# 18 expert tiles and four loose places of any expert, mixing in four half rounds, other places for the last layer's weights

### Which function is being tuned?

```python
x = x + L0(x, cond_8)   # base linear + LoRA of 8 experts, each weighted by cond_8
x = x + L1(x, cond_8)   # MoE, softmax of cond_8, top 2 of 8 experts per sample, + shared MLP
x = x + L2(x, cond_8)   # per-sample matrix: sum_g cond_8[b,g] * weight[g] * mask, + bias
x = x + L3(x, cond_8)   # MLP of the argmax expert per sample
...
# L1, expert and shared MLP (H = 128, I = 512)
g = x @ gate_w; u = x @ up_w; out = (gelu(g) * u) @ down_w
...
# L3 (H = 256), weights and biases gathered by sample
hidden = silu(x @ W_up.T + b_up) * (x @ W_gate.T + b_gate); out = hidden @ W_down.T + b_down
```

### Which lines change?

The 22 tiles become 18. Whatever an expert has beyond its share of tiles goes to four loose places, of any expert, one sample each. For these the weights of four experts are fetched again from DRAM into free space, and TensorE computes the four places together with tokens as the stationary operand (32 columns per place); the result is transposed twice and added to x2. Its steps stand after pairs 2, 3, 4 and 5. VectorE's tables get a longer chain of small operations, and VectorE also takes over the product with the mask from GpSimd. The mixing rounds move to tiles 1 to 4. The operations of L0 are put in another order. SyncE fetches the expert weights after the mask, the four loose weight blocks once the tables are there, all 32 biases at once, and the first part of L3's weights only after the mixing; the parts' homes in the arena change places.

```diff
-N1 = (B * TOP_K + E * (GB - 1)) // GB
+N1 = 18
 S1 = N1 * GB
+SA = S1 + GB
...
-MIX = 1
+MIX_AT = (1, 2, 3, 4)
+LOOSE = 2
...
-            home, at = (arena, b) if b < B // 2 else (late_w3, b - B // 2)
+            home, at = (arena, (b + B // 4) % (B // 2)) if b < B // 2 else (late_w3, b - B // 2)
...
-            sp.dma_start(lead[:, 0:HT + P], lead_d[:, 0:HT + P]).then_inc(in_x[0], 16)
+            sp.dma_start(lead[:, 0:HT + 2 * P], lead_d[:, 0:HT + 2 * P]).then_inc(in_x[0], 16)
             sp.dma_start(cst[:], cst_d).then_inc(in_cst, 16)
-            sp.dma_start(lead[:, HT + P:], lead_d[:, HT + P:]).then_inc(in_x[1], 16)
             sp.dma_start(small[:], small_d).then_inc(in_small, 16)
+            sp.dma_start(lead[:, HT + 2 * P:], lead_d[:, HT + 2 * P:]).then_inc(in_x[1], 16)
             sp.dma_start(shw[:], shared_d).then_inc(in_sh, 16)
-            for e in range(2):
-                sp.dma_start(exw[:, e, :], expert_d[e]).then_inc(in_ex[e], 16)
             sp.dma_start(lm, l2w_d).then_inc(in_l2, 16)
             sp.dma_start(mask, mask_d).then_inc(in_l2, 16)
-            for e in range(2, E):
+            for e in range(E):
                 sp.dma_start(exw[:, e, :], expert_d[e]).then_inc(in_ex[e], 16)
             sp.dma_start(wide[:], wide_d).then_inc(in_wide, 16)
...
-            sp.wait_ge(tab3_ready, 1)
-            e = experts3(0)
-            load_weights(0, e)
             for n in range(E):
                 sp.wait_ge(in_ex[n], 16)
                 sp.sem_inc(ex_there, 1)
-            load_biases(0, e)
+            sp.wait_ge(tabs_ready, TABLES)
+            loose = registers(sp, "loose", GB)
+            for n, e in enumerate(load(sp, loose, tab_e[0:1, N1:N1 + GB], EXPERT)):
+                sp.dma_start(wl[:, n, :], expert_d[ds(e, 1)].rearrange("o p n -> p (o n)")).then_inc(in_loose, 16)
+            sp.wait_ge(tab3_ready, 1)
+            for part in range(4):
+                load_biases(part, experts3(part))
             write_planes(0)
-            e = experts3(1)
-            load_biases(1, e)
             read_planes(0)
             write_planes(1)
-            e = experts3(2)
-            load_biases(2, e)
             read_planes(1)
             sp.wait_ge(mix_done, 2 * GB)
+            load_weights(0, experts3(0))
             e = experts3(1)
+            sp.wait_ge(yl_done, 1)
             load_weights(1, e)
-            e = experts3(3)
-            load_biases(3, e)
-            for part in range(2, 4):
-                e = experts3(part)
-                if part == 3:
-                    for u in range(2):
-                        sp.wait_ge(wg_ready[u], N1 // 2)
-                        sp.wait_ge(wu_ready[u], N1 // 2)
-                        sp.wait_ge(wd_ready[u], N1 // 2)
-                else:
-                    for u in range(2):
-                        tiles = (LAST_USE[GB - 1] - u) // 2 + 1
-                        sp.wait_ge(wg_ready[u], tiles)
-                        sp.wait_ge(wu_ready[u], tiles)
-                        sp.wait_ge(wd_ready[u], tiles)
-                load_weights(part, e)
+            e = experts3(2)
+            for u in range(2):
+                sp.wait_ge(wg_ready[u], N1 // 2)
+                sp.wait_ge(wu_ready[u], N1 // 2)
+                sp.wait_ge(wd_ready[u], N1 // 2)
+            load_weights(2, e)
+            load_weights(3, experts3(3))
...
-            pool.wait_ge(in_l2, 16 * 2)
-            for c in range(2):
-                cols = slice(c * 512, (c + 1) * 512)
-                nc.gpsimd.tensor_tensor(lm[:, cols], lm[:, cols], mask[:, cols], ALU.mult).then_inc(masked, 1)
...
+            loose = registers(pool, "loose", GB)
+            for j, off in enumerate(load(pool, loose, tab_off[0:1, S1:SA], TOKEN[0:GB])):
+                nc.gpsimd.tensor_copy(xl[:, j * S:(j + 1) * S], x1[:, ds(off, S)]).then_inc(xl_ready, 1)
...
+                if i == LOOSE + 1:
+                    act.wait_ge(gl_done, 1)
+                    nc.scalar.activation(gll, pm[0][:], ACT.Gelu_apprx_tanh).then_inc(gll_ready, 1)
+                if i == LOOSE + 2:
+                    act.wait_ge(htl_done, 1)
+                    nc.scalar.copy(htl, pm[0][:]).then_inc(htl_ready, 1)
+                if i == LOOSE + 3:
+                    act.wait_ge(yl_done, 1)
+                    nc.scalar.copy(yl, pm[1][:, 0:P]).then_inc(yl_ready, 1)
...
+            scale_lora(0)
+            scale_lora(1)
+            dve.wait_ge(exp_done, 1)
+            link(V.tensor_scalar(den[:], ex[:], 1.0, None, ALU.add))
+            link(V.reciprocal(wa[:], den[:]))
+            link(V.tensor_tensor(wb[:], ex[:], wa[:], ALU.mult))
+            first_residual(0)
+            link(V.tensor_scalar(wtmp[:], second[:], wb[:, 0:1], None, ALU.mult))
+            link(V.scalar_tensor_tensor(wd[:], first[:], wa[:, 0:1], wtmp[:], ALU.mult, ALU.add))
+            first_residual(1)
...
             shared_mult(0)
+            mask_half(0)
             dve.wait_ge(rank_done, 1)
             V.tensor_copy(tab_3[:], pm[0][0:1, FIRST:FIRST + B]).then_inc(tab3_ready, 1)
             link(V.tensor_copy(cnt[:], pm[0][0:B, COUNT:COUNT + E]))
             link(V.tensor_tensor(ctmp[:], cnt[:].unsqueeze(2).broadcast_to([B, E, NK]),
                                  k("thr").unsqueeze(1).broadcast_to([B, E, NK]), ALU.is_gt))
-            link(V.tensor_reduce(nt[:], ctmp[:], AX, ALU.add))
-            link(V.tensor_tensor(cumt[:], nt[:].unsqueeze(1).broadcast_to([B, E, E]),
-                                 k("cum").rearrange("p (e f) -> p e f", f=E), ALU.mult))
+            link(V.tensor_reduce(full[:], ctmp[:], AX, ALU.add))
+            V.tensor_reduce(fsum[:], full[:], AX, ALU.add).then_inc(chain, 1)
+            links[0] += 1
+            link(V.scalar_tensor_tensor(rest[:], full[:], -float(GB), cnt[:], ALU.mult, ALU.add))
+            link(V.scalar_tensor_tensor(key[:], rest[:], float(E), k("neg_e"), ALU.mult, ALU.add))
+            link(V.tensor_tensor(above[:], key[:].unsqueeze(1).broadcast_to([B, E, E]),
+                                 key[:].unsqueeze(2).broadcast_to([B, E, E]), ALU.is_gt))
+            link(V.tensor_reduce(order[:], above[:], AX, ALU.add))
+            shared_mult(1)
+            link(V.tensor_scalar(extra[:], order[:], fsum[:, 0:1], float(N1), ALU.add, ALU.is_lt))
+            link(V.tensor_tensor(parts[:, 0, :], full[:], extra[:], ALU.add))
+            link(V.scalar_tensor_tensor(rest[:], parts[:, 0, :], -float(GB), cnt[:], ALU.mult, ALU.add))
+            link(V.tensor_scalar(parts[:, 1, :], rest[:], 0.0, None, ALU.max))
+            link(V.tensor_tensor(cumt[:], parts[:].unsqueeze(2).broadcast_to([B, 2, E, E]),
+                                 k("cum").rearrange("p (e f) -> p e f", f=E).unsqueeze(1).broadcast_to([B, 2, E, E]),
+                                 ALU.mult))
             link(V.tensor_reduce(cum[:], cumt[:], AX, ALU.add))
-            shared_mult(1)
-            link(V.tensor_tensor(st[:], cum[:], nt[:], ALU.subtract))
-            link(V.scalar_tensor_tensor(st4[:], st[:], float(GB), pm[0][0:B, RANK:RANK + E], ALU.mult, ALU.add))
-            link(V.scalar_tensor_tensor(pos[:], st4[:], 1.0, sel[:], ALU.add, ALU.mult))
-            link(V.tensor_tensor(eq[:], pos[:].unsqueeze(1).broadcast_to([B, S1, E]),
-                                 k("slot").unsqueeze(2).broadcast_to([B, S1, E]), ALU.is_equal))
             shared_mult(2)
+            rank = pm[0][0:B, RANK:RANK + E]
+            V.tensor_tensor(shift[:], rank, cnt[:], ALU.subtract).then_inc(chain, 1)
+            links[0] += 1
+            link(V.scalar_tensor_tensor(late[:], parts[:, 0, :], -float(GB), rank, ALU.mult, ALU.add))
+            V.scalar_tensor_tensor(at_tile[:], cum[:, 0, :], float(GB), late[:], ALU.mult, ALU.add).then_inc(chain, 1)
+            links[0] += 1
+            link(V.scalar_tensor_tensor(at_loose[:], cum[:, 1, :], float(S1), shift[:], ALU.add, ALU.add))
+            link(V.tensor_tensor(shift[:], at_loose[:], at_tile[:], ALU.subtract))
+            link(V.scalar_tensor_tensor(shift[:], late[:], 0.0, shift[:], ALU.is_ge, ALU.mult))
+            link(V.tensor_tensor(shift[:], shift[:], at_tile[:], ALU.add))
+            link(V.scalar_tensor_tensor(pos[:], shift[:], 1.0, sel[:], ALU.add, ALU.mult))
+            link(V.tensor_tensor(eq[:], pos[:].unsqueeze(1).broadcast_to([B, SA, E]),
+                                 k("slot").unsqueeze(2).broadcast_to([B, SA, E]), ALU.is_equal))
             link(V.tensor_reduce(mt[:], eq[:], AX, ALU.add))
             V.tensor_tensor(mb[:], mt[:], k("blk"), ALU.mult).then_inc(mb_ready, 1)
...
+            mask_half(1)
+            loose = registers(dve, "loose", GB)
+            def add_loose(offs):
+                dve.wait_ge(ytl_done, 1)
+                for u in range(2):
+                    dve.wait_ge(y_added[u], (LOOSE + 4) * GB)
+                for j in range(GB):
+                    past(dve, loose_added, j)
```

(165 more changed lines are left out.)

### Where does the old version spend its time?

One profiled execution on the slowest core, in us unless ns is written; L12 is line 12 of the kernel. 1 busy time (PEld: TensorE's weight loads), 2 busy tenths in 40 slices (PEclk: granted clock), 3 DMA queues, 4 the chain that ended last, 5 costly groups with the idle time before them and its releaser, 6 DMA issues.

```text
span 121.0 us, 3306 instructions
## 1 busy us (share of the span) xinstructions
PE 115.4 (95%) x948; PEld 82.8 (68%) x948; DVE 79.1 (65%) x230; ACT 56.1 (46%) x104; POOL 22.1 (18%) x104
## 2 busy tenths in 40 slices
PE   6999999999999999999999999999999979999962
PEld 4333444343999969698897999999999532445431
DVE  1553599966438677687868676676665545877650
ACT  4400311116476656646474586766764261342530
POOL 3000080013222222222120332222220032121000
PEclk9999999999999999999999999999999999999998
DMA  3999999999990000019458996899999999993011
GB/s 99 317 394 417 427 428 422 421 412 410 388 202 28 5 0 5 0 27 226 131 162 194 181 363 196 180 181 325 399 367 239 342 409 415 411 402 118 22 49 43
DMA packets 14450, 29.53 MB, mean 244 GB/s; under 512 B 1728, under 2 KB 7008, under 8 KB 14432
## 3 DMA queue, kind: packets, MB, share of 16 engines
q1 hardware_dynamic: 14432, 29.31, 73.0%
HBM read 26.68 MB, written 2.62 MB: 242 GB/s over the span
## 4 chain that ended last, share of the span: by engine, by line
PE 94%; DVE 2%; issue 1%; ACT 1%; DVEq 0%; ACTq 0%
PE pg L772 17%; PE py L787 17%; PE pu L778 16%; PE pg L858 7%; PE pg L741 5%; PE py L751 5%; PE pu L744 5%; PE pm L813 3%; PE pg L719 3%; PE py L875 3%; PE pu L715 2%; PE pu L866 2%; PE pm L844 2%; PE py L732 2%; PE py L721 1%; PE pm L850 1%
## 5 line engine op out<-in xcount | busy, mean ns | idle before, releaser
L412 ACT COPY wt<-expert_sb 128x512 f32 x44 | 26.8, 619 | 14.3 <-PE pu L778 8.5
L374 POOL COPY xg<-x 128x32 f32 x88 | 14.7, 213 | 56.2 <-PE pu L778 46.9
L772 PEld LDWEIGHTS pg<-xg,wt 128*128 128x128 f32 x176 | 21.5, 192 | 3.8 <-issue 3.8
L772 PE MATMUL pg<-xg,wt 128*128 128x128 f32 x176 | 23.6, 277 | 0.0
L787 PE MATMUL py<-hb,wt 128*128 128x128 f32 x176 | 23.4, 276 | 0.0
L778 PE MATMUL pu<-xg,wt 128*128 128x128 f32 x176 | 23.3, 275 | 0.0
L605 DVE TENSOR_TENSOR hb<-pu,gl 128x512 f32<-128x512 f32 x22 | 15.2, 692 | 10.6 <-PE pu L778 7.2
L787 PEld LDWEIGHTS py<-hb,wt 128*128 128x128 f32 x176 | 21.4, 192 | 0.2
L778 PEld LDWEIGHTS pu<-xg,wt 128*128 128x128 f32 x176 | 21.4, 192 | 0.0
L620 DVE SCALAR_TENSOR_TENSOR x<-py,wslot,x 128x32 f32 x88 | 16.0, 245 | 8.3 <-PE py L787 7.0
L425 ACT ACTIVATE gl<-pg 128x512 f32<-128x512 f32 x22 | 13.1, 598 | 10.5 <-PE pg L772 10.3
(11 more groups left out here) (110 smaller groups left out, 102.9 us busy)
## 6 DMA issues: line engine op xcount, KB each, us to landing
expert_sb<-expert_dram SPq DMA_DIRECT2D x8, 768.0 KB, 13.3
arena<-l3w_dram SPq DMA_DIRECT2D x16, 384.0 KB, 11.8
expert_sb<-l3w_dram SPq DMA_DIRECT2D x16, 384.0 KB, 10.5
b<-l3b_dram SPq DMA_DIRECT2D x32, 80.0 KB, 5.1
mix_dram<-arena SPq DMA_DIRECT2D x16, 128.0 KB, 3.9
wmix<-mix_dram SPq DMA_DIRECT2D x4, 512.0 KB, 7.1
shared_sb<-shared_dram SPq DMA_DIRECT2D x1, 768.0 KB, 6.4
arena<-l2w_dram SPq DMA_DIRECT2D x1, 512.0 KB, 9.3
```

Source lines behind the costliest of these rows:

```text
L374: nc.gpsimd.tensor_copy(xg[u][:, j * S:(j + 1) * S], x1[:, ds(offs[u * GB + j], S)]).then_inc(xg_ready[u], 1)
L412: return nc.scalar.copy(wt[u][:, lo:lo + I1], exw[:, ds(e, 1), lo:lo + I1].rearrange("p o n -> p (o n)"))
L772: last = mm(pg[u][:, c * TT:(c + 1) * TT], wt[u][:, c * P:(c + 1) * P], xg[u][:], start=True, stop=True)
```

### How fast was the old version?

| | |
|---|---|
| time, median of 3 runs (lowest to highest) | 122.74 us (122.14 to 123.1) |
| profiled execution: its own time / its span | 122.83 us / 121.0 us |
| TensorE busy | 115.4 us (95%) |
| VectorE busy | 79.1 us (65%) |
| ScalarE busy | 56.1 us (46%) |
| GpSimd busy | 22.1 us (18%) |
| DMA | 29.53 MB, 244 GB/s over the span |
| mean granted TensorE clock | 0.996 |
| chain that ended last | TensorE 94%, VectorE 2% of the span |

### What did the forecast say?

The prediction took TensorE, busy 95% of the span, to bound the kernel. Its terms, 122.7 - 10.7 + 4.5 + 1.0 + 2.2, gave 119.7 us; it said 119.5 us, range 117.3 to 122.0 us.

### Faster or slower?

Change in run time: -3.0%.

| | before | after |
|---|---|---|
| time, median of 4 runs (lowest to highest) | 122.75 us (122.14 to 123.1) | 118.75 us (118.46 to 119.42) |
| profiled execution: its own time / its span | 122.83 / 121.0 us | 118.57 / 116.3 us |
| TensorE busy | 115.4 us (95%) | 108.1 us (93%) |
| VectorE busy | 79.1 us | 75.1 us |
| DMA | 29.53 MB, 244 GB/s | 32.64 MB, 281 GB/s |

The ratio is 0.970 (95% interval 0.966 to 0.973): 4.0 us less.

What follows compares the result with a forecast made beforehand.

Steps and rivals of the forecast that it cites:

- the four tiles fewer: TensorE's chain of tiles: a tile follows the one before at 2.68 us, so dropping four takes off 10.7 us.
- The loose places' work: TensorE's added steps between tiles: 4.5 us with switches, plus 1 us for waits of denser mixing and handing over between engines.
- The products: Loose places on TensorE: gate and up sets 2.0 us, down product 1 us, taken from the last layer's form.
- the five transposes: Transposes for the loose places: claimed to add about 1 us.
- The delay of the first tile: Start of the tiles, 30.69 us before: some 2.2 us later, as VectorE's longer table chain makes TensorE wait.
- VectorE's own sum: Table chain during the shared MLP: about 14 more operations of some 0.2 us, mask product 0.7 us, less about 1.5 us.
- the 1.5 us: VectorE's table chain: about this much given back by smaller tables and a GpSimd no longer working beside it.
- The last layer's weights should still come in time: Last stage: two last parts issued at the tiles' end; before, 16 transfers went out 87.89 to 99.66 us, seventh group 112 us.

### Why the prediction came out right in its time, and which steps missed

The main cause of the measured 4.0 us is the four tiles fewer: 22 tiles put back into the changed kernel cost 9.8 us (128.59 us against 118.75), and between the first tile and the last stage 10.7 us, which is 4 x 2.68. The prediction had that term as 10.7 us. It gave 119.5 us; the time is 118.75. But the terms behind it were off in both directions, so that it came this near is in part luck.

- **The loose places' work**, put at 4.5 us and 1 us of waits, was 4.7 us: 3.4 us of TensorE's steps, 0.4 us of slower gates behind them, and 0.9 us while VectorE, busy with the loose sums, was late with a tile's weights. The products, taken from the last layer's of the same form, came out near (2.9 us for 3); the five transposes, put at 1 us, took 0.55. With the loose work left out the tiles' stage was 4.7 us shorter. (With this input the experts' samples fill 18 tiles exactly, so the loose places were spare and the time is paid for other inputs.)
- **The delay of the first tile**, put at 2.2 us, was 0.5 us in the changed kernel's trace, and 1.2 us in the trace of the kernel with the first weights fetched early, where the tables and the loose work are the same (31.78 us; 1.0 us of it a wait for the input). This term was mis-sized, in the step from VectorE to TensorE. VectorE's own sum, 14 more operations at about 0.2 us and 0.7 us for half of the mask product, less 1.5 us, gives 2.0; from its first multiplication of the shared MLP to the complete tables it took 1.7 us more. Of the 1.5 us the smaller tables gave 0.4 (four operations at 0.1 each), and 1.1 came from three operations that before stood beside GpSimd's mask product (L365) and took 1.65 us from the first to the end of the last, where three of their kind now take 0.5. But the reordered first layer let VectorE's first multiplication of the shared MLP begin at 13.14 us instead of 13.74, which paid for the mask product, so the tables were complete only 1.1 us later (26.81 us against 25.74). And TensorE did not pass that on in full: it waited 0.9 us, once, and had itself won 0.5 us in the first layer. Timelines of GpSimd and VectorE before, then VectorE's after:

```profile
13.74 0.69 DVE L541 TENSOR_TENSOR hb<-pu,gl 128x512 f32<-128x512 f32 x1 [1.35 <-PE pu L744]
...
15.34 2.51 POOL L365 TENSOR_TENSOR arena<-arena 128x512 f32<-128x512 f32 x2 [13.60 <-DMA arena<-mask_dram]
...
16.21 0.42 DVE L556 TENSOR_TENSOR st<-cum,nt 32x8 f32<-32x8 f32 x1
16.67 0.15 DVE L557 SCALAR_TENSOR_TENSOR st<-st,pm 32x8 f32<-32x8 f32 x1
16.85 1.01 DVE L558 SCALAR_TENSOR_TENSOR pos<-st,sel 32x8 f32<-32x8 f32 x1
...
25.58 0.16 DVE L586 CAST tab_a<-ec 1x20 int32<-1x20 f32 x1
```

```profile
13.14 0.69 DVE L559 TENSOR_TENSOR hb<-pu,gl 128x512 f32<-128x512 f32 x1 [0.97 <-PE pu L828]
...
19.59 0.15 DVE L603 TENSOR_TENSOR shift<-shift,at_tile 32x8 f32<-32x8 f32 x1
19.78 0.15 DVE L604 SCALAR_TENSOR_TENSOR pos<-shift,sel 32x8 f32<-32x8 f32 x1
...
26.65 0.16 DVE L635 CAST tab_a<-ec 1x16 int32<-1x16 f32 x1
```

  The same product of 8 columns (pos) took 1.01 us beside GpSimd and 0.15 us without it, and the one of the three that reads PSUM (pm) was not slowed. Each of the two slow ones ended within 0.01 us of one of GpSimd's two instructions of 1.28 us (16.62 and 17.85 us). The Trainium skill, page GPSIMD Engine Reference, section Specifications, says that GpSimd's SBUF interfaces are shared with VectorE and contend with VectorE instructions that have two SBUF inputs; the three rows agree. Moving the mask product back was not tried, so the size of this term rests on the two traces.
- **"The last layer's weights should still come in time"** failed. The last group waited 0.78 us for them, and that wait understates it: the weights had become a second bound beside TensorE. The step looked at when the last 16 of the 32 blocks are issued (to 99.66 us before) and found the seventh group only at 112 us. It left out that blocks land some time after their issue (10.5 us in the median for these 16), and that TensorE's need for them comes earlier with every tile that goes. Before, the DMA engines moved some 410 GB/s from 96 to about 109 us, and the last group began at 113.99 us. After, they move some 400 GB/s from 76 to 107 us without a pause and the last block lands at 109.3 us, but the last group was ready for it at 108.5 us, 5.5 us earlier than before. The same three-microsecond stretches before and then after (busy us by engine, clock, DMA share, GB/s):

```profile
105.00:108.00 3.00, 3.00 (x62) 1.82 (x53) 2.35 (x7) 1.07 (x4) 0.46 (x1) 1.00 1.03 416
108.00:111.00 3.00, 3.00 (x46) 1.44 (x47) 2.39 (x7) 1.57 (x6) 0.92 (x2) 1.00 0.59 214
```

```profile
105.00:108.00 3.00, 3.00 (x51) 1.42 (x43) 1.99 (x5) 1.16 (x5) 0.18 (x1) 1.00 0.90 322
108.00:111.00 3.00, 2.22 (x36) 1.03 (x28) 1.66 (x4) 0.68 (x2) 0.00 (x0) 1.00 0.18 53
```

  What keeps the transfers from ending earlier with TensorE is their late start: before, a quarter of the 12.6 MB was fetched by about 36 us; now all of it goes out after 70 us. With the loose work left out TensorE waited 6.0 us for weights and the time was 118.2 us, half a microsecond less, which is within the intervals; with the first quarter of the weights fetched early as well (and the loose places' own 3.1 MB not fetched) it was 112.93 us, there was no wait, and the transfers' full rate ended at about 100 us instead of 107. So in the changed kernel TensorE's work and the transfers end within 1 us of each other.

In the span: 4 tiles -10.7, loose work +4.7, first tile +0.5, weights +0.8, together -4.7 us (121.0 to 116.3). The prediction's delay of the first tile was 1.7 us too dear, its loose work 0.8 us too dear, and its last stage 0.8 us too cheap, which partly cancel. So the span fell by 1.7 us more than the terms give (4.7 us against 3.0), but the median time only by 1.0 us more; 0.4 us of the difference is time outside the span.

What delays the weights to 70 us was not isolated. SyncE issues the 32 biases from 31.4 to 52.1 us and the planes' first write at 52.1 us, yet putting two of their four parts later moved the weights by at most 2.6 us, and the kernel became no faster (119.4 us; without the loose work 119.9 us against 118.2). Without the loose work the last biases queued behind 16 weight blocks: issued from 79 to 84 us, they landed by 95 us, 9.2 to 11.3 us after their issue, where the median in the changed kernel is 2.9 us. The Trainium skill, page DMA: Bandwidth & Descriptors, section Queues, rings and completion order, says that each DMA engine consumes the descriptors of a ring in order; the 9.2 to 11.3 us agree.

### What carries over to other kernels?

When a change shortens the work of the busiest engine, add up the bytes that must have landed by the end and the time at which the first of them can go out, and compare their landing, not the issue of the last, with the need as the change moves it: space taken for something new can turn an early fetch into a late one. An engine that is busy for 93% of the span need not set the end alone; leaving out some of its work and looking at whether the end moves shows it (TensorE came 5.5 us earlier to the last stage, and the time fell by 0.5). A fix in an in-order DMA queue moves a wait as easily as it removes one.

### What did the runs show of the hardware?

In the run with two parts of the biases put later and the loose work left out, TensorE was busy for 0.76 of the 5 us from 90 us on, at a granted clock of 0.99; in the next 5 us the clock was 0.50 (the 1.2 GHz level) and then 0.83, and one group of the last layer took 1.94 us instead of 1.06. With the loose work alone left out its waits of up to 2.3 us, with work between them, left the clock at 1.00 in the profiled execution. So in these two about the same sum of waiting (5.8 and 6.0 us) cost TensorE its clock in one piece, and not in three. It need not always be so: other executions of the kernel with the loose work alone left out had a mean clock of 0.967 to 0.994 over their span, and where it fell there is not known.

The first tile began between 30.2 and 32.0 us in the profiled executions of kernels whose first layer is the same: at 30.2 to 30.6 us in three without the loose work, at 31.1 to 32.0 us in three with it. With the loose work TensorE's products waited 0.2 to 1.0 us for the input, without it they did not. Why that transfer landed later there stays open.
